# All first products of expert A ahead of its second ones, and hi and lo halves of wo in one 512-column matmul

## The diff under test

The first products of expert A are all put before its second products, and ScalarE and VectorE take their pieces in the matching order. The upper and lower halves of a weight now lie side by side in one tile, and `project_A` and `project_duo` multiply the upper hidden part by both in one matmul of 512 columns: columns 0 to 255 of a bank get upper by upper, columns 256 to 511 upper by lower; a second matmul of 256 columns adds lower by upper to columns 256 to 511. A block of A so takes a whole bank, and its four blocks sit in both `out_bank` and both `job_bank`. Draining a bank takes a ScalarE copy of the right half and a VectorE addition of the left half. hidden_duo(DUO1, 0) moves behind project_A(7).

```diff
...
         raw_job = [(raw[6], raw[7]), (raw[8], raw[0]), (raw[2], raw[4]), (raw[3], raw[5]), (raw[1], raw[4]), (raw[2], raw[5])]
-        home = [(sb(f"home{i}_hi", [P, WCOL], F32R), sb(f"home{i}_lo", [P, WCOL], F32R)) for i in range(3)]
+        both = [sb(f"home{i}", [P, 2, WCOL], F32R) for i in range(3)]
+        home = [(w[:, 0, :], w[:, 1, :]) for w in both]
         x_raw = sb("x_raw", [P, DC, TOK])
         x_hi, x_lo = sb("x_hi", [P, DC, TOK], F32R), sb("x_lo", [P, DC, TOK], F32R)
...
         hid_full, hid_taken, h_lo_done = sem("hid_full"), sem("hid_taken"), sem("h_lo_done")
         a_used, block_done, unit_done = sem("a_used"), sem("block_done"), sem("unit_done")
         s_drained, unit_copied, e_loaded, xt_loaded = sem("s_drained"), sem("unit_copied"), sem("e_loaded"), sem("xt_loaded")
+        s_low_kept, unit_low_kept = sem("s_low_kept"), sem("unit_low_kept")
         e_written = [sem(f"e_written{u}") for u in range(4)]
         place_step, rows_named, placed, e_rows_named = sem("place_step"), sem("rows_named"), sem("placed"), sem("e_rows_named")
...
             return w[P * a:P * b].rearrange("(p n) -> p n", p=P)
-        A_to = [out_bank[k // 2][:, k % 2 * D:(k % 2 + 1) * D] for k in range(BLOCKS)]
+        A_to = (*out_bank, *job_bank)
+        A_DRAIN = (2, 3, 0, 1)
         B_to = [o[:, 0:D] for o in (*out_bank, *job_bank)]
         gate_parts = job_bank[1][:, 0:D]
...
                 pe.wait_ge(w_lo_done, A_WO + 1 + f // FOUR)
                 pe.wait_ge(h_lo_done, splits_to(f))
                 for k in range(BLOCKS):
-                    for i, (h, w) in enumerate(((h_hi, home[1][0]), (h_lo, home[1][0]), (h_hi, home[1][1]))):
-                        mm = pe.matmul(A_to[k], h[:, f, k * P:(k + 1) * P], w[:, f * D:(f + 1) * D],
-                                       start=(f == 0 and i == 0 and k % 2 == 0), stop=(f == FC - 1 and i == 2), skip_group_check=True)
+                    t = slice(k * P, (k + 1) * P)
+                    pe.matmul(A_to[k][:, :].rearrange("p (i d) -> p i d", d=D), h_hi[:, f, t], both[1][:, :, f * D:(f + 1) * D],
+                              start=(f == 0), stop=False, skip_group_check=True)
+                    mm = pe.matmul(A_to[k][:, D:2 * D], h_lo[:, f, t], home[1][0][:, f * D:(f + 1) * D],
+                                   start=False, stop=(f == FC - 1), skip_group_check=True)
                 mm.then_inc(a_used, 1)
             def project_B(k, *steps):
...
                 for f in steps:
                     if f == 0:
                         if k < 2:
-                            pe.wait_ge(s_drained, 1)
+                            pe.wait_ge(s_drained, BLOCKS)
                         elif k == 2:
                             pe.wait_ge(unit_copied, DUO2 + 1)
                         else:
...
             def project_duo(u):
-                hi, lo = home[u - DUO1]
+                hi = home[u - DUO1][0]
                 a, b = ((duo_hi, duo_lo), (h_hi, h_lo))[u - DUO1]
+                if u == DUO1:
+                    pe.wait_ge(s_drained, A_DRAIN.index(3) + 1)
                 if u == DUO2:
                     pe.wait_ge(unit_copied, TWINS1 + 1)
                 for f in range(FC):
                     if f % FOUR == 0:
                         pe.wait_ge(w_lo_done, (DUO1_WO, DUO2_WO)[u - DUO1] + 1 + f // FOUR)
                         pe.wait_ge(h_lo_done, splits_to(DUO_FOURS[u - DUO1] + f // FOUR))
-                    for i, (h, w) in enumerate(((a, hi), (b, hi), (a, lo))):
-                        mm = pe.matmul(unit_bank(u)[:, 0:D], h[:, f, 0:PT], w[:, f * D:(f + 1) * D],
-                                       start=(f == 0 and i == 0), stop=(f == FC - 1 and i == 2))
+                    pe.matmul(unit_bank(u)[:, :].rearrange("p (i d) -> p i d", d=D), a[:, f, 0:PT], both[u - DUO1][:, :, f * D:(f + 1) * D],
+                              start=(f == 0), stop=False, skip_group_check=True)
+                    mm = pe.matmul(unit_bank(u)[:, D:2 * D], b[:, f, 0:PT], hi[:, f * D:(f + 1) * D],
+                                   start=False, stop=(f == FC - 1), skip_group_check=True)
                 mm.then_inc(unit_done, 1)
             def hidden_twins(u, half):
...
             def project_twins(u):
                 turned = (T1_TURN, T1_TURN + 1) if u == TWINS1 else T2_TURN
-                if u == TWINS2:
+                if u == TWINS1:
+                    pe.wait_ge(s_drained, A_DRAIN.index(2) + 1)
+                else:
                     pe.wait_ge(unit_copied, DUO1 + 1)
                 for f in range(FC):
                     if f % FOUR == 0:
...
                                    skip_group_check=True)
                     if c == DC - 1:
                         mm.then_inc(hid_full, 1)
-            hidden_A(2)
-            hidden_A(3)
-            hidden_A(4)
-            project_A(0)
-            hidden_A(5)
-            hidden_A(6)
-            project_A(1)
-            hidden_A(7)
+            for f in range(PLAIN, FC):
+                hidden_A(f)
+            for f in range(4):
+                project_A(f)
             hidden_twins(TWINS1, 0)
             hidden_twins(TWINS1, 1)
-            project_A(2)
-            project_A(3)
+            project_A(4)
             turn_hidden(TWINS1, 0)
             turn_hidden(TWINS1, 1)
-            project_A(4)
             project_A(5)
-            hidden_duo(DUO1, 0)
             project_A(6)
             project_A(7)
+            hidden_duo(DUO1, 0)
             project_twins(TWINS1)
             hidden_duo(DUO1, 1)
             hidden_duo(DUO2, 0)
...
                 act.wait_ge(unit_done, u + 1)
                 if u >= 2:
                     act.wait_ge(e_written[u - 2], 16)
-                act.activation(unit_out[u % 2][:, :], unit_bank(u)[:, 0:D], ACT.Copy).then_inc(unit_copied, 1)
+                if u in (DUO1, DUO2):
+                    act.activation(unit_out[u % 2][:, :], unit_bank(u)[:, D:2 * D], ACT.Copy).then_inc(unit_low_kept, 1)
+                else:
+                    if u > 0:
+                        act.wait_ge(unit_copied, u)
+                    act.activation(unit_out[u % 2][:, :], unit_bank(u)[:, 0:D], ACT.Copy).then_inc(unit_copied, 1)
             batches = {}
...
             for i in range(3):
                 act.wait_ge(wiA_loaded[2 + i], 16)
                 upper(A_WI + i)
-            relu_A(0)
-            relu_A(1)
+            for f in range(4):
+                relu_A(f)
             act.wait_ge(woA_loaded[0], 16)
             upper(A_WO)
-            relu_A(2)
-            relu_A(3)
             relu_A(4)
+            relu_A(5)
             act.wait_ge(woA_loaded[1], 16)
             upper(A_WO + 1)
-            relu_A(5)
+            relu_A(6)
+            relu_A(7)
             act.wait_ge(placed, 1)
             look_up(TWINS1)
             for place in (4, 5):
                 act.activation(xs_raw[:, :, place * S:(place + 1) * S], by_batch(x_raw, batches[place]), ACT.Copy).then_inc(xs_twins1_done, 1)
-            relu_A(6)
-            relu_A(7)
             keep_twins(TWINS1, 0)
             keep_twins(TWINS1, 1)
             relu_twins(TWINS1, 0)
             relu_twins(TWINS1, 1)
+            act.wait_ge(a_used, FC)
+            for k in A_DRAIN:
+                act.activation(s_out[:, k, :], A_to[k][:, D:2 * D], ACT.Copy).then_inc(s_low_kept, 1)
             relu_duo(DUO1, 0)
             act.wait_ge(gathered[0][1], 16)
-            act.wait_ge(hid_full, FC)
             upper(DUO1_WO)
             upper(DUO1_WO + 1)
-            act.wait_ge(a_used, FC)
-            for i in range(DC):
-                a = act.activation(s_out[:, 2 * i:2 * i + 2, :], out_bank[i][:, :].rearrange("p (k d) -> p k d", d=D), ACT.Copy)
-            a.then_inc(s_drained, 1)
             copy_unit(TWINS1)
             relu_duo(DUO1, 1)
             relu_duo(DUO2, 0)
...
                                                  in1=pair[:, :, 0], op0=ALU.mult, op1=ALU.add))
                 dve.tensor_scalar(row_to[:, :], row_f[:, 1, :], table[:, T_TOKEN:T_TOKEN + 1], None, ALU.add).then_inc(e_rows_named, 1)
+            def add_unit(u):
+                dve.wait_ge(unit_low_kept, u - DUO1 + 1)
+                dve.tensor_tensor(unit_out[u % 2][:, :], unit_bank(u)[:, 0:D], unit_out[u % 2][:, :], ALU.add).then_inc(unit_copied, 1)
+
             count_labels()
             choose_duos()
             choose_twins()
...
                 dve.tensor_tensor(x_lo[:, c], x_raw[:, c], x_hi[:, c].bitcast(F32), ALU.subtract).then_inc(x_lo_done, 1)
             for i in range(3):
                 lower(A_WI + i)
-            low_A(0)
-            low_A(1)
+            for f in range(4):
+                low_A(f)
             lower(A_WO)
-            low_A(2)
-            low_A(3)
             low_A(4)
             rank_batches()
             fill_places()
...
             low_A(6)
             low_A(7)
             name_e_rows()
+            for i, k in enumerate(A_DRAIN):
```

(4 more changed lines are left out.)

## What the kernel has to compute

```
# B=64 batches of S=64 tokens, D=256, F=1024; 8 batches (512 tokens) per core
def _dense(x, wi_, wo_):
    return jax.nn.relu(x @ wi_) @ wo_
s0 = _dense(x, swi[0], swo[0])          # shared expert A, all tokens
s1 = _dense(x, swi[1], swo[1])          # shared expert B, all tokens
wi_sel = wi[type_label]                 # one of 5 experts per batch
wo_sel = wo[type_label]
h = jax.nn.relu(jnp.einsum('bsd,bdf->bsf', x, wi_sel))
eo = jnp.einsum('bsf,bfd->bsd', h, wo_sel)
gate_in = jnp.concatenate([eo[:, 0], s0[:, 0], s1[:, 0]], axis=-1)
w = jax.nn.softmax(jax.nn.relu(gate_in @ g1) @ g2, axis=-1)
return x + eo * w[:, 0] + s0 * w[:, 1] + s1 * w[:, 2]
```

## Where the time went without the edit

| what | before |
|---|---|
| time, median of 3 runs | 92.0 us (91.87 to 92.05) |
| the profiled execution's own span (slowest core) | 90.8 us |
| spans of the 8 cores | 89.6 to 90.8 us, mean granted clock 0.991 to 1.000 |
| PE busy | 83.0 us, 91% |
| weight loads (PEld) busy | 64.5 us, 71% |
| VectorE (DVE) busy | 39.9 us, 44% |
| ScalarE (ACT) busy | 34.5 us, 38% |
| GpSimd (POOL) busy | 20.0 us, 22% |
| share of the chain that ended last | PE 78%, DMA 10%, SPq 3%, DVE 2%, ACT 1%, issue 1% |
| DMA | 20.40 MB; 0.96 to 1.02 busy from 10 to 50 us |

### Profiler output for the unedited kernel

One profiled execution on the slowest core, in us unless ns is written; L12 is line 12 of the kernel. 1 busy time (PEld: TensorE's weight loads), 2 busy tenths in 40 slices (PEclk: granted clock), 3 DMA queues, 4 the chain that ended last, 5 costly groups with the idle time before them and its releaser, 6 DMA issues.

```text
span 90.8 us, 1378 instructions; the slowest of 8 cores (89.6 to 90.8 us)
## 1 busy us (share of the span) xinstructions
PE 83.0 (91%) x536; PEld 64.5 (71%) x536; DVE 39.9 (44%) x77; ACT 34.5 (38%) x57; POOL 20.0 (22%) x27
## 2 busy tenths in 40 slices
PE   5499991999999999999999999999999999999930
PEld 2134680989339999867999349866688899689930
DVE  0289645985700001830348305358444352108940
ACT  4423819425340404831283254977243420020000
POOL 1005887307674000004803200400400000000000
PEclk9999999999999999999999999999999999999998
DMA  1969999999999989999999949998012400000053
GB/s 45 285 142 310 312 349 334 332 343 350 357 318 354 318 332 365 332 321 339 332 347 318 338 179 188 283 323 311 9 58 78 153 0 0 7 0 0 0 166 65
DMA packets 5462, 20.40 MB, mean 225 GB/s; under 512 B 976, under 2 KB 2384, under 8 KB 3664
## 3 DMA queue, kind: packets, MB, share of 16 engines
q0 software_dynamic: 1920, 13.11, 42.0%
q1 hardware_dynamic: 3120, 6.89, 26.0%
q10 hardware_dynamic: 416, 0.32, 1.1%
HBM read 19.27 MB, written 1.05 MB: 224 GB/s over the span
## 4 chain that ended last, share of the span: by engine, by line
PE 78%; DMA 10%; SPq 3%; DVE 2%; ACT 1%; issue 1%
PE hid L311 17%; PE out_bank L330 13%; DMA raw<-swo_in 10%; PE hid L365 8%; PE job_bank L425 8%; PE hid L400 8%; PE out_bank L349 7%; PE job_bank L380 7%; PE job_bank L349 6%; SPq L218 2%; PE hid L412 2%; DVE home_lo L678 1%; ACT home_hi L570 1%; PE job_bank L496 1%; SPq L221 1%
## 5 line engine op out<-in xcount | busy, mean ns | idle before, releaser
L678 DVE TENSOR_TENSOR home_lo<-raw,home_hi 128x1024 fp32r<-128x1024 f32 (+1 forms) x13 | 14.1, 1100 | 9.2 <-ACT home_hi L570 9.1
L661 DVE SCALAR_TENSOR_TENSOR h_lo<-hid,h_hi 128x512 fp32r<-128x512 f32 x18 | 12.1, 688 | 11.2 <-ACT h_hi L540 11.2
L540 ACT ACTIVATE h_hi<-hid 128x512 fp32r<-128x512 f32 x18 | 10.4, 596 | 11.9 <-PE hid L311 9.2
L570 ACT ACTIVATE home_hi<-raw 128x1024 fp32r<-128x1024 f32 (+1 forms) x13 | 12.1, 956 | 3.7 <-DMA raw<-swo_in 2.0
L311 PE MATMUL hid<-x_hi,home_hi 128*128 128x512 f32 x28 | 11.7, 417 | 0.0
L330 PE MATMUL out_bank<-home_hi,h_hi 128*128 128x256 f32 x32 | 9.4, 294 | 1.8 <-DVE home_lo L678 1.8
L311 PE MATMUL hid<-x_lo,home_hi 128*128 128x512 f32 x28 | 11.0, 392 | 0.0
L311 PE MATMUL hid<-x_hi,home_lo 128*128 128x512 f32 x28 | 10.9, 390 | 0.0
L330 PE MATMUL out_bank<-home_hi,h_lo 128*128 128x256 f32 x32 | 9.0, 282 | 0.0
L330 PE MATMUL out_bank<-home_lo,h_hi 128*128 128x256 f32 x32 | 9.0, 282 | 0.0
L258 POOL DMA_INDIRECT raw<-wo_in,row_of x6 | 5.6, 941 | 14.9 <-PE job_bank L425 13.5
(11 more groups left out here) (103 smaller groups left out, 137.4 us busy)
## 6 DMA issues: line engine op xcount, KB each, us to landing
raw<-swo_in SPq DMA_DIRECT2D x2, 512.0 KB, 9.8
raw<-swi_in SPq DMA_DIRECT2D x1, 1024.0 KB, 9.6
raw<-swo_in SPq DMA_DIRECT2D x1, 1024.0 KB, 7.6
raw<-swi_in SPq DMA_DIRECT2D x3, 256.0 KB, 5.9
g_sb<-g_in SPq DMA_DIRECT2D x1, 768.0 KB, 9.0
x_raw<-x_in SPq DMA_DIRECT2D x2, 256.0 KB, 3.8
xs_raw<-xt_in SPq DMA_DIRECT2D x1, 512.0 KB, 11.3
e_out<-e_rows SPq DMA_DIRECT2D x1, 512.0 KB, 4.3
```

The costliest lines, as they stand in the source:

```text
L540: act.activation(to, frm, how).then_inc(hid_taken, 1)
L570: act.activation(hi[:, a:b], src[:, a:b], ACT.Copy).then_inc(w_hi_done, 1)
L661: dve.scalar_tensor_tensor(out=to, in0=frm, scalar=0.0, in1=upper_part.bitcast(F32), op0=ALU.max, op1=ALU.subtract).then_inc(h_lo_done, 1)
L678: dve.tensor_tensor(lo[:, a:b], src[:, a:b], hi[:, a:b].bitcast(F32), ALU.subtract).then_inc(w_lo_done, 1)
```

## Timing with the edit

New time over old: 0.9946, so faster.

| what | before | after |
|---|---|---|
| time, median | 92.0 us (17 of 18 runs from 91.66 to 92.74) | 91.59 us (91.09 to 92.52) |
| ratio after to before | | 0.9946, interval 0.9924 to 0.9969 |
| span of the profiled execution | 90.8 us | 89.3 us |
| spans of its 8 cores | 89.6 to 90.8 us | 87.5 to 89.3 us |

By the ratio the kernel is 0.5 us faster, with an interval from 0.3 to 0.7 us (the two medians lie 0.4 us apart), where 2.2 us were forecast; 91.59 us lies outside the range of 89.3 to 90.6 us. The two profiled spans differ by 1.5 us, three times as much as the times do. One number explains part of that: in 17 runs after the change and 22 of the kernel before, the time is 1.9 to 2.2 us above the slowest core's span, 2.07 us in the middle.

What follows compares the result with a forecast made beforehand. TensorE was taken to bound the kernel from 15.87 us to 87 us. The hole's -1.8 us, the merge's -0.5 us and the last gather's +0.1 us summed to -2.2 us: 89.8 us, range 89.3 to 90.6 us (8 in 10).

Steps and rivals of the forecast that it cites:

- The hole's term, -1.8 us: TensorE ahead of project_A(0): hidden_A(5) to (7) fill its 1.8 us wait for the first wo piece, -1.8 us.
- The merge, -0.5 us: project_A and the two duos: 32 and 16 pairs of matmuls become one each, about 10 ns less per pair, -0.5 us.
- The sum's base: Whole kernel: the terms' sum of -2.2 us was to give a time of 89.8 us.
- The last gather, +0.1 us: Last job's wi: lands at 47.6 us, wanted near 48.0 us, so TensorE waits nothing or a few tenths, +0.1 us.
- The drains: Added VectorE work falls into its idle time; the job bank TWINS1 needs is drained behind hidden_duo's 1.8 us.
- The way to a slower end: Drains and moved first products hold back a hid buffer or gather; PE stands some 2.5 us, 92.3 us; slower: chance 0.03.

Runs made afterwards that it cites:

- the kernel with the late issue: Kernel before, with SyncE issuing expert A's two wo loads only once the last wi piece has landed: 101.8, 102.6 and 103.0 us, a fourth execution 112.3 us.

## Looking back

### Why the prediction was wrong

2.2 us were forecast and 0.5 us came. The main cause: project_A(0), the first of expert A's second products, was preceded by a wait of TensorE of 1.8 us (the hole) in one core of the eight of the profiled execution, and filling it was to bring four fifths of the gain. The other seven cores had 0 to 0.8 us of it, and one without any took 90.4 us against the profiled core's 90.8 us. As the time is that of the slowest core, filling the hole could take only 0.4 us off this execution. With the new order alone the kernel gained 0.4 us.

- **The hole's term, -1.8 us: this step failed.** It said that TensorE's wait for the lower half of the first wo piece is 1.8 us and that filling it takes 1.8 us off the end. That holds for the one core and not for the time, which the next slowest core then sets. The local mechanism was right: the wait is gone in all eight cores after the change, and no later wait took it back. With the new order alone TensorE's list from the first split matmul to project_B(2) is 69.25 us long, as in a core without a hole before, and the kernel took 91.81 us against 92.15 us, 0.4 us (0.1 to 0.6) instead of 1.8 us. The wait arose where the first matmuls came early and wo came late: the core with 1.8 us began its split matmuls at 9.4 us, and its ScalarE could take wo only at 13.5 us. The four cores that began last, at 10.7 to 11.0 us, waited for nothing. In those TensorE's late start, not wo, sets the end, and the order does not touch that: two of them began at 11.04 us and issued their last matmul at 86.4 us, the core with the hole at 86.8 us. Why the start varies from core to core stays open.
- **The merge, -0.5 us: right in kind, 0.14 us too large.** 69.25 us of TensorE work became 68.89 us, 0.36 us, about 8 ns for each of 48 pairs instead of 10 ns. With the merge alone, in the old order, the kernel took 91.78 us against 92.15 us, 0.4 us (0.2 to 0.7). By the ratios the two parts alone sum to 0.8 us and both together measured 0.5 us; the intervals are wide enough for both to be so, and whether some is lost when they are put together stays open.
- **The sum's base.** The sum took 2.2 us from 92.0 us, a median, though the 1.8 us came from an execution whose slowest core took 90.8 us. The usual slowest core of the kernel before takes 90.1 us. The same sum with 0.4 us for the hole (90.8 us to the 90.4 us of the next core) and 0.36 us for the merge gives 91.2 us, an estimate; 91.59 us was measured, and that rest is not explained.
- **The last gather, +0.1 us: nearly right, with a wrong reason.** It was said that the data would land at 47.6 us and be wanted at 48.0 us, because the queue does not move with TensorE. No core waits for it. In core 4 after the change it was issued at 27.7 us, landed 20.0 us later and was wanted at 47.7 us: the slack is used up. Its issue did move, from 27.6 us in core 3 before to 28.5 us in core 7 after: there it waits for the first products of TWINS1, which end at 28.2 us, where before they had ended at 26.7 us, while GpSimd was still at the gather ahead of it.
- **The drains: right.** The ScalarE copies and VectorE additions that empty A's four banks take from 34.87 to 36.71 us in core 7 of the kernel after, beside the 1.78 us of DUO1's first products, and TensorE waits for none.
- **The way to a slower end** (TensorE standing 2.5 us later on, held back by the drains or a gather) did not come about: in no core after the change does the list of TensorE's waits have one behind the two at the start.

The last gather and its first reader in core 4 after the change, from two answers on single lines:

```profile
L261 POOL DMA_INDIRECT raw<-wi_in,row_of x1: 935/935/935, 27.7 to 27.7; - x1
DMA to landing us min/median/max: 20.0/20.0/20.0
```

```profile
L408 PE MATMUL hid<-raw,xs_raw x16: 592/592/643, 47.7 to 50.8; 128*64 128x512 f32 x16
```

A reader can find the failed step in the profile before. The chain of core 3 passes through the wo load and ScalarE; that of core 0 passes through the first load of wi (`swi_in`) and TensorE's first matmuls and never meets wo. The long wait lay in one core of eight, and the profile of the slowest core tends to show the core with the most of whatever differs between cores.

The Trainium skill, "TensorE: Matmul & The Clock Gate", section "Wait — 56ns, not 53.3ns?", puts matmuls back to back at N columns over 2.4 GHz plus a fixed 2.5 ns. By it a merged pair would save 2.5 ns, and 48 pairs 0.12 us (an estimate). The traces show more: 120 ns a step at 256 columns and 229 ns at 512, which is 13 and 16 ns above the columns' own 107 and 213 ns, and 0.36 us in all; here the measurement decides.

### What to carry to other kernels

A wait in the profile of the slowest core is worth its length only if the other cores have it too: ask for the waits and spans of every core first, and price a filled hole by the core that would be the slowest without it (90.4 us here, against 90.8 us). Where a start that varies from core to core feeds one long list of matmuls, the end follows the start, and a hole in an early core costs only what carries it past the end of the latest. Two matmuls that share the operand loaded into TensorE (here the upper hidden part), merged into one of 512 columns, save some 8 ns a pair here; that needs many pairs to be seen.

### What the runs showed of the hardware that was not expected

- The cores of one execution start differently with the same program: the first split matmul comes at 9.4 to 11.0 us before the change and 9.7 to 11.1 us after it. After the change the last project_B matmul follows it by 74.7 to 75.1 us in every core; before it followed by 75.4 us in cores without a hole and by 77.4 us in the one with 1.8 us. The spread of the core spans (standard deviation) is 0.37 us over 22 runs before the change and 0.48 us over 17 runs after it.
- A load issued later took longer as well: the first half of A's wo, 512 KB issued at 4.0 us, landed 9.5 us later, at 13.5 us, in core 3; issued at 9.9 us it landed at 20.3 us, 10.4 us later, in core 4 of the kernel with the late issue. Two gathers had been issued ahead of it by then, at 7.4 and 9.0 us, where none had at 4.0 us; that they are the reason is not tested. The issue came 5.9 us later, and the landing 6.8 us.
- A long wait costs more than itself. In the kernel before with wo issued 5.9 us later, TensorE stood for 8.2 us in core 4; the granted clock fell to 0.50 (the level of 1.2 GHz) and stayed there to 28 us, so that the 12 matmuls of hidden_A(5) and (6) took 4.04 us instead of 2.75 us. The profiled executions of the kernels before and after have no such stretch: their waits ahead of a second product are 1.8 us at most, at a clock of 1.00.
